# Weight transfers laid out for each kind of core, and x tiles loaded two and two, in a recurrent layer on 8 cores

### What does this kernel compute?

```python
x: (4, 4096, 1024) f32;  Wk, Wv, Wr, Wo: (1024, 1024);  ffn_W: (32, 1024, 1024), 8 of them selected
xn = layernorm(x)
k, v, r = xn @ Wk.T, xn @ Wv.T, sigmoid(xn @ Wr.T);  kv = k * v
for t in sequence:                       # per batch and feature
    wkv[t] = state + exp(time_first) * kv[t]
    state  = exp(-exp(time_decay)) * state + kv[t]
s = (r * wkv) @ Wo.T
g = silu(xn @ (sum_k weights[k] * ffn_W[ids[k]]).T + bias)
out = x + s * g
```

### What does the change do?

The weights become twelve equal transfers of 2,048 columns, each a k and v block or two r blocks, in an array that the host lays out for each kind of core. Even cores get the order of before. Odd cores get the eight k and v blocks first and then r. The first eight are sent by code that all cores share; the last four follow at once on even cores and at slots 12, 20, 28 and 36 on odd cores. On odd cores the last x tile that a weight transfer gates waits for transfer 6 in place of 5. In the opening SyncE sends x tiles 0 and 1, waits until tile 0 has landed, and then sends 2 and 3.

```diff
-W_EB = 3 * D
+N_W = NB + NB // 2
+W_POS = 2 * D
+N_W_SHARED = 8
...
+        self.w_at = {slot: N_W_SHARED + i for i, slot in enumerate(w_slots)}
...
+    def kv_pos(self, eb):
+        return self.weights.index(("kv", eb))
+    def r_pos(self, i):
+        return self.weights.index(("r", i))
...
-FIRST = Half(0, 5, 3, 6, [2, 3, 4, 5, 5], list(range(12, 38, 2)) + [44, 52, 60], [32, 36],
+KV = [("kv", eb) for eb in range(NB)]
+R = [("r", i) for i in range(NB // 2)]
+FIRST = Half(0, 5, 3, 6, KV[0:3] + R[0:1] + KV[3:4] + R[1:2] + KV[4:6] + R[2:3] + KV[6:8] + R[3:4],
+             [2, 4, 6, 7, 7], list(range(12, 38, 2)) + [44, 52, 60], [], [32, 36],
              [(m, ob) for m in range(3) for ob in range(NB)], first_rest())
-SECOND = Half(5, 3, 3, 2, [2, 3, 4, 5, 5],
+SECOND = Half(5, 3, 3, 2, KV + R, [2, 3, 4, 5, 6],
               [13, 17, 21, 25, 29, 33, 37, 40, 43, 46, 49, 51, 54, 57, 60, 62],
-              [54, 58],
+              [12, 20, 28, 36], [54, 58],
...
-    d_w = nc.dram_tensor("w", [NB, P, W_EB], F32, kind="ExternalInput").ap()
+    d_w = nc.dram_tensor("w", [N_W, P, W_POS], F32, kind="ExternalInput").ap()
...
+                kv = half.kv_pos(eb)
...
-                        e.wait_ge(q_w[eb], 16)
+                        e.wait_ge(q_w[kv], 16)
...
-                    product(pk[n % 2], w_kvr, eb * W_EB, rows).then_inc(t_k, 1)
+                    product(pk[n % 2], w_kvr, kv * W_POS, rows).then_inc(t_k, 1)
...
+                    r = half.r_pos(eb // 2)
                     if m == 0 and eb % 2 == 0:
-                        e.wait_ge(q_wr[eb // 2], 16)
+                        e.wait_ge(q_w[r], 16)
...
-                    product(pr[n % 2], w_kvr, eb * W_EB + 2 * D, rows).then_inc(t_r, 1)
+                    product(pr[n % 2], w_kvr, r * W_POS + eb % 2 * D, rows).then_inc(t_r, 1)
...
+    def load_w(e, i):
+        e.dma_start(out=w_kvr[:, i * W_POS:(i + 1) * W_POS], in_=d_w[i]).then_inc(q_w[i], 16)
...
         e.wait_ge(q_x[0], 16)
-        load_kv(e, 0)
+        load_w(e, 0)
         scale_and_shift(e, 0)
-        load_kv(e, 1)
+        load_w(e, 1)
         scale_and_shift(e, 1)
-        load_kv(e, 2)
+        load_w(e, 2)
         scale_and_shift(e, 2)
-        load_r(e, 0)
+        load_w(e, 3)
         scale_and_shift(e, 3)
-        load_kv(e, 3)
-        load_r(e, 1)
-        load_kv(e, 4)
-        load_kv(e, 5)
-        load_r(e, 2)
-        load_kv(e, 6)
-        load_kv(e, 7)
-        load_r(e, 3)
+        for i in range(4, N_W_SHARED):
+            load_w(e, i)
...
+        if not half.w_at:
+            for i in range(N_W_SHARED, N_W):
+                load_w(e, i)
         e.wait_ge(t_warm, 1)
...
+            if n in half.w_at:
+                load_w(e, half.w_at[n])
...
-            for t in range(TPC):
-                load_rows(e, t, t)
+            load_rows(e, 0, 0)
+            load_rows(e, 1, 1)
+            e.wait_ge(q_x[0], 16)
+            load_rows(e, 2, 2)
+            load_rows(e, 3, 3)
```

More of the change, by code:

```diff
@@ L35, with __init__ @@
 N_CST = 122
-W_EB = 3 * D
+N_W = NB + NB // 2
+W_POS = 2 * D
+N_W_SHARED = 8
 class Half:
-    def __init__(self, n_warm, n_main, lead, ring_from, x_after, mix_slots, wo_slots, ahead, rest):
+    def __init__(self, n_warm, n_main, lead, ring_from, weights, x_after, mix_slots, w_slots,
+                 wo_slots, ahead, rest):
         self.n_warm = n_warm
@@ L51, in __init__ @@
         self.ring_from = ring_from
+        self.weights = weights
         self.x_after = x_after
+        self.w_at = {slot: N_W_SHARED + i for i, slot in enumerate(w_slots)}
         self.mix_at = {slot: u for u, slot in enumerate(mix_slots)}
@@ L150, in build_program @@
     sb = lambda name, shape, dt: es.enter_context(nc.sbuf_tensor(name, shape, dt))
-    w_kvr = sb("w_kvr", [P, NB * W_EB], BF16)
+    w_kvr = sb("w_kvr", [P, N_W * W_POS], BF16)
     w_o = sb("w_o", [P, NB * D], BF16)
@@ L195, in build_program @@
     q_x = [sem(f"q_x{i}") for i in range(N_ROWS)]
-    q_w = [sem(f"q_w{i}") for i in range(NB)]
-    q_wr = [sem(f"q_wr{i}") for i in range(NB // 2)]
+    q_w = [sem(f"q_w{i}") for i in range(N_W)]
     q_wo = [sem(f"q_wo{i}") for i in range(2)]
@@ L315, in tensor_program @@
         e.wait_ge(q_w[1], 16)
-        product(pk[1], w_kvr, W_EB, rows, 0, HC)
+        product(pk[1], w_kvr, W_POS, rows, 0, HC)
         transposes(3, head_bank[3], last_head_bank)
-        product(pv[1], w_kvr, W_EB + D, rows, 0, HC)
+        product(pv[1], w_kvr, W_POS + D, rows, 0, HC)
         e.wait_ge(a_head, 1)
@@ L322, in tensor_program @@
         product(pv[0], w_kvr, D, rows, HC, CH).then_inc(t_v, 1)
-        product(pk[1], w_kvr, W_EB, rows, HC, CH).then_inc(t_k, 1)
-        product(pv[1], w_kvr, W_EB + D, rows, HC, CH).then_inc(t_v, 1)
+        product(pk[1], w_kvr, W_POS, rows, HC, CH).then_inc(t_k, 1)
+        product(pv[1], w_kvr, W_POS + D, rows, HC, CH).then_inc(t_v, 1)
         for c in range(half.n_chunk):
@@ L342, in tensor_program @@
                     e.wait_ge(v_kv, n - 1)
-                    product(pv[n % 2], w_kvr, eb * W_EB + D, rows).then_inc(t_v, 1)
+                    product(pv[n % 2], w_kvr, kv * W_POS + D, rows).then_inc(t_v, 1)
                 if m >= 0:
+                    r = half.r_pos(eb // 2)
                     if m == 0 and eb % 2 == 0:
-                        e.wait_ge(q_wr[eb // 2], 16)
+                        e.wait_ge(q_w[r], 16)
                     if NB * m + eb >= 2:
                         e.wait_ge(a_r, NB * m + eb - 1)
-                    product(pr[n % 2], w_kvr, eb * W_EB + 2 * D, rows).then_inc(t_r, 1)
+                    product(pr[n % 2], w_kvr, r * W_POS + eb % 2 * D, rows).then_inc(t_r, 1)
                 t = tile_at(n, half.tiles())
@@ L791, in blocks @@
         return w.reshape(NB, P, NB, P).transpose(0, 3, 2, 1).reshape(NB, P, D)
-    w = np.ascontiguousarray(np.concatenate(
-        [blocks(L0_attn_Wk), blocks(L0_attn_Wv), blocks(L0_attn_Wr)], axis=2))
+    wk, wv, wr = blocks(L0_attn_Wk), blocks(L0_attn_Wv), blocks(L0_attn_Wr)
+    part = {("kv", eb): np.concatenate([wk[eb], wv[eb]], axis=1) for eb in range(NB)}
+    part.update({("r", i): np.concatenate([wr[2 * i], wr[2 * i + 1]], axis=1)
+                 for i in range(NB // 2)})
+    w = [np.ascontiguousarray(np.stack([part[name] for name in half.weights]))
+         for half in (FIRST, SECOND)]
     wo = np.ascontiguousarray(
@@ L822 @@
         xt = np.zeros((D, TOK), np.float32)
-        part = x[b, 0:TOK] if h == 0 else x[b, TOK:SEQ]
-        xt[:, TOK - part.shape[0]:] = part.T
-        in_maps.append({"x": np.ascontiguousarray(x[b]), "xt": xt, "w": w, "wo": wo,
+        own = x[b, 0:TOK] if h == 0 else x[b, TOK:SEQ]
+        xt[:, TOK - own.shape[0]:] = own.T
+        in_maps.append({"x": np.ascontiguousarray(x[b]), "xt": xt, "w": w[h], "wo": wo,
                         "wsel": wsel, "cst": cst, "identb": identb})
```

### What did one profiled run look like?

The page is one execution under the profiler, slowest core; times in us unless marked ns, Lnnn a source line. Parts: engine busy times, 40 slices in busy tenths (PEclk is TensorE's granted clock), DMA queues, the critical chain, the costliest instruction groups (busy, mean ns, idle before and its releaser), DMA issues.

```text
span 397.2 us, 6318 instructions; the slowest of 8 cores (388.6 to 397.2 us)
## 1 busy us (share of the span) xinstructions
PE 374.1 (94%) x1894; PEld 170.3 (43%) x1894; DVE 254.7 (64%) x428; ACT 128.8 (32%) x177; POOL 66.2 (17%) x131
## 2 busy tenths in 40 slices
PE   3794979999999999999999999999999999999995
PEld 1461434444444444444444444444444444444443
DVE  2553478887787777777887777766666533444433
ACT  1431335344343353353334333332122322221121
POOL 1541133231231131232122111200100000000000
PEclk9998889999999999999999999999999999999999
DMA  6999995998879788979929517795910154444522
GB/s 191 189 187 184 203 253 155 215 210 153 175 177 185 132 190 185 165 163 189 174 75 166 106 26 134 130 234 141 175 40 1 40 155 149 154 139 160 158 82 87
DMA packets 35834, 59.84 MB, mean 151 GB/s; under 512 B 21072, under 2 KB 21328, under 8 KB 33488
## 3 DMA queue, kind: packets, MB, share of 16 engines
q0 software_dynamic: 4832, 25.17, 36.9%
q1 hardware_dynamic: 11664, 29.37, 23.2%
q10 hardware_dynamic: 19296, 4.82, 8.5%
HBM read 73.50 MB, written 6.29 MB: 201 GB/s over the span
## 4 chain that ended last, share of the span: by engine, by line
PE 86%; DMA 9%; POOL 2%; DVE 1%; issue 1%; ACT 0%; DVEq 0%; POOLq 0%; ACTq 0%
PE pv L281 35%; PE pk L281 26%; PE pk L377 10%; PE pr L281 10%; DMA w_kvr<-w 8%; PE pm L294 2%; DMA outr<-x 1%; PE pt L275 1%; DVE s_st L407 1%; POOL w_kvr L693 1%; POOL s_rstd L681 0%; POOL w_kvr L689 0%; ACT xn L550 0%; DVE y_sb L532 0%; POOL s_nmr L684 0%
## 5 line engine op out<-in xcount | busy, mean ns | idle before, releaser
L281 PE MATMUL pk<-xnt,w_kvr 128*128 128x512 bf16 (+1 forms) x528 | 123.8, 378 | 9.4 <-DMA w_kvr<-w 9.4
L281 PE MATMUL pv<-xnt,w_kvr 128*128 128x512 bf16 (+1 forms) x528 | 122.8, 376 | 0.0
L471 DVE TENSOR_TENSOR_SCAN y_sb<-s_dec,carry,kv_sb 128x512 f32<-128x512 f32 x64 | 82.2, 1285 | 5.5 <-DVE kv_sb L464 0.5
L281 PEld LDWEIGHTS pk<-xnt,w_kvr 128*128 128x128 bf16 x528 | 50.0, 98 | 72.2 <-issue 20.5
L281 PEld LDWEIGHTS pv<-xnt,w_kvr 128*128 128x128 bf16 x528 | 52.1, 99 | 60.4 <-issue 3.1
L464 DVE TENSOR_TENSOR kv_sb<-k_sb,pv 128x512 f32<-128x512 f32 x64 | 44.0, 687 | 40.7 <-PE pv L281 39.0
L581 ACT COPY k_sb<-pk 128x512 f32<-128x512 f32 x64 | 37.5, 586 | 91.3 <-PE pk L281 88.3
L377 PE MATMUL pk<-xnt,w_m 128*128 128x512 bf16 x192 | 45.4, 379 | 0.0
L281 PE MATMUL pr<-xnt,w_kvr 128*128 128x512 bf16 x192 | 45.4, 379 | 0.0
L281 PE MATMUL pv<-outr,w_o 128*128 128x512 bf16 (+1 forms) x192 | 44.5, 375 | 0.0
L613 ACT ACTIVATE k_sb<-pk,s_bias 128x512 f32<-128x512 f32 x24 | 16.5, 688 | 62.4 <-PE pk L377 62.4
(11 more groups left out here) (56 smaller groups left out, 184.1 us busy)
## 6 DMA issues: line engine op xcount, KB each, us to landing
wst<-wsel POOLq DMA_DIRECT2D x16, 1024.0 KB, 9.5
outr<-x SPq DMA_DIRECT2D x20, 512.0 KB, 8.0
w_kvr<-w POOLq DMA_DIRECT2D x12, 512.0 KB, 16.2
xbuf<-x SPq DMA_DIRECT2D x12, 512.0 KB, 8.5
xbuf<-xt SPq DMA_DIRECT2D x24, 256.0 KB, 3.2
yt<-kv_sb SPq DMA_DIRECT2D x12, 256.0 KB, 2.2
yt<-y_sb SPq DMA_DIRECT2D x11, 256.0 KB, 2.2
w_o<-wo POOLq DMA_DIRECT2D x2, 1024.0 KB, 14.0
```

Of the source, the lines that this page charges most:

```text
L281: mm = e.matmul(bank[:, lo:hi], weights[:, base + db * P: base + (db + 1) * P], moving[:, db * CH + lo: db * CH + hi], start=(db == 0), st ...
L471: e.tensor_tensor_scan(out=y_sb[n % 2][:, 1:1 + CH], data0=s_dec[:, eb:eb + 1].broadcast_to((P, CH)), data1=kv_sb[n % 2][:], initial=carry ...
```

### How fast was the old version?

| | |
|---|---|
| time, median of 3 | 400.7 us |
| lowest, highest | 399.32, 416.75 us |
| profiled execution: its own time, span of its slowest core | 398.89, 397.2 us |
| spans of even cores 0, 2, 4, 6 | 388.6, 391.4, 389.6, 389.3 us |
| spans of odd cores 1, 3, 5, 7 | 395.5, 397.2, 397.0, 396.8 us |
| TensorE matmul busy, of the slowest core | 374.1 us (94%) |
| VectorE, ScalarE, GpSimd busy | 64%, 32%, 17% |
| chain that ended last | TensorE 86%, DMA 9%, GpSimd 2% |
| shares of 16 DMA engines: GpSimd's queue, SyncE's queue | 36.9%, 23.2% |

### Faster or slower?

Slower: a run takes 3.7% more time than it did.

| | before | after |
|---|---|---|
| time, median of 4 | 400.5 us | 415.17 us |
| lowest, highest | 399.32, 416.75 us | 412.27, 417.49 us |
| ratio after to before, 95% interval | | 1.037 (1.026 to 1.048) |
| even cores, profiled execution | 388.6 to 391.4 us | 386.1 to 387.3, and 404.2 on core 0 |
| odd cores, profiled execution | 395.5 to 397.2 us | 400.1 to 414.1 us |

What follows compares the result with a forecast made beforehand. The prediction took the odd cores to set the time, their opening bound by weights. They would end near 387 us, leaving core 2 slowest near 390: 397.2 less 7.2, or 392 to 393.5 from the times. Forecast 392.6 us, range 389 to 397.

Steps and rivals of the forecast that it cites:

- the odd cores set the time, and their opening was bound by weights: Odd cores end last, core 3 at 397.2 us against 391.4 on core 2; their first five chunks wait on unneeded r loads.
- 10 us from the opening: Odd cores' opening, k and v sent before r: 11 us of waits less 1 us for tile 7's x; end near 387.
- 11 us of waits and slow stretch: Core 3, 29.52 to 61.82 us: 32.3 us, of which products and transposes take 21.3; the rest was held to be removable.
- a clock of 0.82: Core 3's opening: the clock given for the 3.57 us row, in the slow stretch behind the waits for weights.
- The sum: Whole kernel: 397.2 us less 7.2, as core 2 then sets the time; taken from the times, 392 to 393.5 us.
- 1.5 us on the even cores, from x tiles sent two and two: Even cores' opening: two x tiles in front free the queues, first weights go out earlier; core 2 ends near 390 us.
- their r transfers come later, under matmuls, and cost nothing if the queue keeps up: Odd cores, r transfers at slots 12 to 36: claimed to cost nothing, being hidden under matmuls.
- The named way to slower: Late x tiles 2 and 3, and r at slots 12 to 36 delaying mix and x tiles: about 409 us; slower 0.04.

### Why was the prediction wrong?

The main cause of the outcome, 415.2 us after 400.5: four r weight transfers of the odd cores, moved from the opening to slots 12, 20, 28 and 36, now go out while DMA transposes of x tiles are in flight. On the odd cores packets of both then hang for 3 to 12.5 us, the transpose that TensorE needs lands after 13 to 28 us where none took over 12 before, and TensorE waits up to 14.9 us for it at a chunk's start. With r sent right behind k and v, all else kept, spans of odd cores over 395 us fell from 16 of 20 to 1 of 16. With r late but every transpose on TensorE, no odd core ended above 401.3 us, and the executions lay between 401.2 and 402.9 us. Neither version is faster than the kernel before: the first took 402.9 us in the median beside 400.1, as even cores stood out in two of its four executions, and the second 402.3 beside 398.4.

- **Right: the odd cores set the time, and their opening was bound by weights.** TensorE's waits for weights on them went from between 8.0 and 9.4 us to 1.2 at most.
- **Too large: 10 us from the opening.** The prediction took 11 us of waits and slow stretch and kept 1 us back for x tiles. The next chunk started 5.3 to 8.9 us earlier, 7.0 in the mean of the four odd cores. TensorE waited 0.4 to 1.4 us for each of four normalized tiles and 1.0 to 1.9 us for VectorE's product of k and v. Odd cores without a stall ended at 388 to 393 us and not at 387.
- **A misread clock.** The prediction gave the first product behind the longest wait for weights, 3.57 us long on core 3, a clock of 0.82. That is the mean over 30 to 40 us; in the row itself the granted clock was 0.50, the level of 1.2 GHz. The sum does not use the 0.82. Over the first 60 us of core 3 the clock rose from 0.91 to 1.00 as the waits went.
- **Too small: 1.5 us on the even cores, from x tiles sent two and two.** Cores 2, 4 and 6 ended 5.2, 3.5 and 2.0 us earlier. The mechanism is there: TensorE's first matmuls came behind 10.1 to 11.3 us of waiting in place of 13.1 to 13.9. But with four x tiles at once and all else of the change kept, even cores without a stall were only 1.0 us slower in the mean (387.5 against 386.5, and 390.1 before the change). Most of the gain came from something else in the change. It was not that r left the odd cores' opening: with r sent there right behind k and v, the even cores without a stall ended at 386.7 us in the mean too. What is left is the new layout, or k and v ahead of r on the odd cores beside them, which no run separated.
- **The step that failed: "their r transfers come later, under matmuls, and cost nothing if the queue keeps up".** Put at nothing, it cost every odd core of the profiled execution 7.5 to 20.2 us of TensorE's time in waits for transposes, the longest of each core 5.8 to 14.9 us. The queue did keep up as bytes go: with no DMA transposes it carried the same transfers on core 7 at a DMA share of 0.8 to 0.9, and TensorE did not wait. It failed as a matter of what was in flight beside what. The prediction asked how full the queue was, not what else the slots held; those four slots lie 4 to 5 us behind the third transpose of a chunk.
- **The named way to slower**, that x tiles 2 and 3 land late behind weights and that the late r transfers hold back the mix and x tiles, had the right culprit in the late r transfers. It had the wrong victims: in the profiled execution mix and x tiles never made TensorE wait behind the opening, DMA transposes did. With x tiles 0 to 3 sent at once the stalls stayed, so its other half had no part. Its 409 us rests on no sum, so that it lies near the measured time is luck. It was given a chance of 0.04, as if a stall needed a full queue.

A stall is paid twice. On core 3 of the changed kernel the waits for transposes sum to 20.2 us; behind the longest of them the first product ran at 3.57 us instead of 1.89, at a granted clock of 0.50, the level of 1.2 GHz. The core ends 23 us behind the 391 us of one without a stall, which leaves some 3 us for the lower clock, an estimate.

What stays open: why a packet hangs. The runs show that DMA transposes in flight are needed: with none, one packet of all eight cores took 3.0 us and none longer. Packets of GpSimd's cast transfers are in nearly all the stretches with long packets, but no run left those out, so it is not shown that they are needed. Late r transfers (4,096 B packets, right behind a mix transfer) set the hanging off far more often than mix transfers alone, 16 of 20 spans of odd cores against 1 of 16. Whether it is the packet's size, the cast, or two transfers in a row was not tried, nor whether the hang begins in the transpose or in its neighbour. With each late r transfer held until the chunk's transposes had landed, no r packet took over 2.1 us, yet 6 of 16 spans of odd cores were over 395 us; there the long packets are mix and x ones, and why they hang more often than with r in the opening is open too. Even cores run one and the same program with r late, with r right behind k and v, and with r held until the transposes have landed; they stand out in 6 of 52 spans there, and in 4 of 56 of the kernel before; that shows no effect of the change on them.

The Trainium skill, in "DMA: Bandwidth & Descriptors", section "Rules for kernel authors", says that a transpose next to ordinary DMAs needs nothing. It says so beside transposes that have to be kept apart for the data to be right, and these runs do not speak against it as a rule on the data. For the time they show that the neighbour matters, a transpose of 22.5 us beside an r transfer against 9.5 us at most on the same core without late ones.

### What carries over to other kernels?

A transfer moved off the opening is not free just because the queues have room in its new slot: look at which other transfers are in flight there, DMA transposes above all, and if there are any, send it before they begin: that took the stalls off the odd cores here. To hold it until they have landed was not enough, as 6 of 16 spans of odd cores still had one. When a time is that of the slowest of eight cores, a stall that hits each core now and then costs nearly its full length each time; read the spans of all cores over several executions, not the profile of one. And when one wait goes, price the next one in the same stretch: here 7 of the 10 us expected came in the mean, as normalized tiles and VectorE's product were next in line.

### What did the runs show of the hardware?

- DMA packets can hang for 3 to 12.5 us on odd cores (17.3 us on core 0) while throughput falls, on core 7 from 234 to 34 GB/s, when cast transfers from GpSimd's queue and DMA transposes of one core overlap. With no DMA transposes one packet in eight cores reached 3.0 us.
- The hang is not in the transpose's data alone: the longest packets on core 7 were 4-byte completion writes on the transposes' queue, 12.5 us.
- A DMA transpose of a 128 x 1024 bf16 tile landed in 3 to 12 us before the change, on odd cores at DMA shares of 0.73 to 0.95; the median on odd cores stayed between 5.7 and 8.3 us in all versions that used it, also where single ones took 20 us and more.
